# Attention of 32-step sequences: block-diagonal probabilities, or one small matmul for each sequence

**Profile.** How to read it: one execution, slowest core, us unless ns; L and a number is a source line. 1 busy time by engine, 2 the same in 40 slices (tenths; PEclk the granted TensorE clock), 3 DMA queues, 4 the chain that set the end, 5 groups by cost and what they waited for, 6 DMA issues and landing times.

```text
span 393.2 us, 17818 instructions
## 1 busy us (share of the span) xinstructions
PE 383.8 (98%) x7572; PEld 281.5 (72%) x7572; DVE 306.1 (78%) x715; ACT 237.8 (60%) x446; POOL 232.2 (59%) x179
## 2 busy tenths in 40 slices
PE   7999999999999999999999999999999999999995
PEld 3788888874766666665675665675667699888884
DVE  1566667769989868868778788698678997988886
ACT  3347666646796586586586585684677645344342
POOL 9445777757966459669669669679999600000000
PEclk9999999999999999999999999999999999999998
DMA  7491000030010001201101102100000000000000
GB/s 275 167 381 70 0 1 0 0 107 2 3 55 29 27 2 36 70 0 53 53 0 53 53 0 64 43 0 27 27 2 2 3 3 2 2 29 27 0 27 27
DMA packets 6132, 16.90 MB, mean 43 GB/s; under 512 B 992, under 2 KB 2528, under 8 KB 5728
## 3 DMA queue, kind: packets, MB, share of 16 engines
q1 hardware_dynamic: 5696, 16.45, 11.8%
q10 hardware_dynamic: 416, 0.16, 0.2%
HBM read 15.57 MB, written 1.05 MB: 42 GB/s over the span
## 4 chain that ended last, share of the span: by engine, by line
PE 80%; DVE 10%; ACT 3%; POOL 2%; DMA 2%; issue 1%; SPq 0%; DVEq 0%
PE ps_qk L405 10%; PE ps_qk L407 10%; PE ps_qk L406 10%; PE ps_s L531 7%; PE ps_o L547 6%; PE ps_s L423 6%; PE ps_o L423 4%; PE ps_s L416 4%; PE ps_o L405 3%; PE ps_o L406 3%; PE ps_o L407 3%; PE ps_s L405 3%; PE ps_s L407 3%; PE ps_s L406 3%; DMA w_gru<-w_hh_dram 2%; PE ps_o L416 2%
## 5 line engine op out<-in xcount | busy, mean ns | idle before, releaser
L1303 POOL TENSOR_TENSOR arena<-arena 128x1024 f32<-128x1024 f32 x32 | 75.6, 2364 | 45.6 <-DVE arena L985 45.4
L782 ACT COPY k_bd<-arena 32x1024 f32<-32x1024 f32 x64 | 66.8, 1045 | 5.5 <-POOL arena L1303 4.6
L981 DVE TENSOR_TENSOR arena<-ps_qk,tab 128x1024 f32<-128x1024 f32 x32 | 38.9, 1216 | 26.0 <-PE ps_qk L407 25.8
L806 ACT COPY p_bd<-turned 32x512 f32<-32x512 f32 x64 | 39.4, 616 | 25.9 <-DVE turned L1014 25.0
L405 PE MATMUL ps_qk<-hs_hi,w_lo 128*128 128x512 f16 (+2 forms) x132 | 48.9, 374 | 0.4 <-DVE hs_lo L1073 0.3
L407 PE MATMUL ps_qk<-hs_hi,w_hi 128*128 128x512 f16 (+2 forms) x132 | 48.9, 373 | 0.0
L406 PE MATMUL ps_qk<-hs_lo,w_hi 128*128 128x512 f16 (+2 forms) x132 | 48.9, 373 | 0.0
L405 PE MATMUL ps_s<-o_hi,w_lo 128*128 (+1 forms) x128 | 34.9, 273 | 0.3 <-DVE arena L1196 0.3
L405 PE MATMUL ps_o<-w_hi,hs_lo 128*128 128x256 f16 x128 | 34.9, 273 | 0.2 <-ACT v_s L799 0.2
L406 PE MATMUL ps_o<-w_lo,hs_hi 128*128 128x256 f16 x128 | 34.9, 273 | 0.0
L407 PE MATMUL ps_o<-w_hi,hs_hi 128*128 128x256 f16 x128 | 34.9, 273 | 0.0
(11 more groups left out here) (170 smaller groups left out, 1061.2 us busy)
## 6 DMA issues: line engine op xcount, KB each, us to landing
raw_qk<-w_qk_dram SPq DMA_DIRECT2D x6, 512.0 KB, 3.3
arena<-w_first_dram SPq DMA_DIRECT2D x1, 2520.0 KB, 9.8
arena<-w_first_dram SPq DMA_DIRECT2D x1, 2100.0 KB, 14.4
raw_v<-w_v_dram SPq DMA_DIRECT2D x7, 256.0 KB, 2.6
raw_o<-w_o_dram SPq DMA_DIRECT2D x7, 256.0 KB, 2.6
w_gru<-w_conv_dram SPq DMA_DIRECT2D x1, 1024.0 KB, 4.7
xT<-x_t_dram SPq DMA_DIRECT2D x1, 896.0 KB, 9.0
w_gru<-w_ih_dram SPq DMA_DIRECT2D x1, 768.0 KB, 4.5
```

What stands on the lines that cost most here:

```text
L782: last = nc.scalar.copy(k_bd[rows, :, half * BH:(half + 1) * BH, h, :], k_s[rows, :, half * BH:(half + 1) * BH, :])
L806: last = nc.scalar.copy(p_bd[part, half, :, STEPS * b:STEPS * (b + 1)], turned[part, half, :, :])
L981: nc.vector.tensor_tensor(into[:, 0].rearrange("p a b t -> p (a b) t"), src.rearrange("p a b t -> p (a b) t"), over(cos, 2 * BH), ALU.mult)
L1303: nc.gpsimd.tensor_tensor(into, both[:, 0], both[:, 1], ALU.add).then_inc(qk_rotated, 1)
```

**Old kernel.**

- time, median of 3: 394.85 us (394.43 to 395.54)
- the profiled execution: 395.04 us, its span 393.2 us
- TensorE matmul busy: 383.8 us (98%) x7572
- TensorE weight load busy: 281.5 us (72%)
- VectorE, ScalarE, GpSimd busy: 306.1, 237.8, 232.2 us
- share of TensorE in the chain that ended last: 80%
- granted TensorE clock, mean: 0.997

**Reference program.**

```python
q, k = apply_rope(q, k, pos, pos)
s = jnp.einsum('bhqd,bhkd->bhqk', q, k) * scale
s = jnp.where(causal[None, None], s, -jnp.inf)
a = jax.nn.softmax(s, axis=-1)
out = jnp.einsum('bhqk,bhkd->bhqd', a, v)      # the step that the change touches
...
return jnp.einsum('blp,hp->blh', out, Wo) + bo
```

**Patch.** The copies into `p_bd` and `p_bd` itself are gone. Each sequence's `turned` block (32 partitions, 32 columns) moves through the 32 rows of TensorE on its own partitions, with that sequence's values for one head (32x64) as weights. For each half, sequences 0 and 1 of every tile are computed, one into each bank of `ps_o`; TensorE then waits until those matmuls have ended, and sequences 2 and 3 follow in the same way. A bank now holds every second sequence and not a pair of heads, so the copies out of it are strided, and both banks are announced together. Half 1 waits for both banks at its start. The conditions on `o_split` in `project_v` change to match.

```diff
             def attend(g, half):
 
-                pe.wait_ge(prob_spread, g * 2 + (half + 1))
                 if half == 0:
                     pe.wait_ge(v_ready, g * 4 + 4)
-                for hp in range(HP):
-                    if half == 1 and attended_in(g, half) is ps_o:
-                        pe.wait_ge(o_split, g * 4 + (hp + 1))
+                elif attended_in(g, half) is ps_o:
+                    pe.wait_ge(o_split, g * 4 + 2)
+                pe.wait_ge(prob_turned, g * 2 + (half + 1))
+                for first in range(0, TILE_B, 2):
+                    if first > 0:
+                        pe.wait_ge(attended_first, g * 2 + (half + 1))
                     for tile in range(TILES_H):
-                        for e in range(2):
-                            head = 2 * hp + e
-                            mm = pe.matmul(attended_in(g, half)[HEAD_DIM * e:HEAD_DIM * (e + 1), hp, tile * P:(tile + 1) * P],
-                                           v_s[:, half * TILES_H + tile, head * HEAD_DIM:(head + 1) * HEAD_DIM],
-                                           p_bd[:, half, tile * PER_GROUP + head, :], start=True, stop=True,
-                                           skip_group_check=True)
-                    mm.then_inc(attended, 1)
+                        for head in range(PER_GROUP):
+                            hp, e = divmod(head, 2)
+                            for b in range(first, first + 2):
+                                rows = slice(STEPS * b, STEPS * (b + 1))
+                                at = (hp * TILES_H + tile) * 2 * STEPS + first // 2 * STEPS
+                                mm = pe.matmul(attended_in(g, half)[HEAD_DIM * e:HEAD_DIM * (e + 1), b % 2, at:at + STEPS],
+                                               v_s[rows, half * TILES_H + tile, head * HEAD_DIM:(head + 1) * HEAD_DIM],
+                                               turned[rows, half, tile * PER_GROUP + head, :], start=True, stop=True,
+                                               skip_group_check=True)
+                    mm.then_inc(*((attended, 2) if first > 0 else (attended_first, 1)))
...
-                nc.scalar.copy(o_hi[:, hp, half * TH:(half + 1) * TH], attended_in(g, half)[:, hp, :]).then_inc(o_headed, 1)
+                half, bank = n // 2, n % 2
+                nc.scalar.copy(part_o(o_hi, half, bank), attended_part(g, half, bank)).then_inc(o_headed, 1)
...
-            def spread_p(g, half, blocks=range(TILE_B)):
-
-                act.wait_ge(prob_turned, g * 2 + (half + 1))
-                for b in blocks:
-                    part = slice(STEPS * b, STEPS * (b + 1))
-                    last = nc.scalar.copy(p_bd[part, half, :, STEPS * b:STEPS * (b + 1)], turned[part, half, :, :])
-                if b == TILE_B - 1:
-                    last.then_inc(prob_spread, 1)
...
+                nc.vector.tensor_tensor(part_o(o_lo, half, bank), attended_part(g, half, bank), part_o(o_hi, half, bank), ALU.subtract)\
                     .then_inc(o_split, 1)
...
-            nc.gpsimd.memset(p_bd[:, :, :, :], 0.0).then_inc(pool_set, 1)
```

More of the change, by code:

```diff
@@ L158, in block_kernel @@
         turned = sb("turned", [P, 2, TILES_H * PER_GROUP, STEPS])
-        p_bd = sb("p_bd", [P, 2, TILES_H * PER_GROUP, P])
         o_hi = sb("o_hi", [P, HP, TOKENS], F16)
@@ L244, in attended_in, with attended_part, part_o @@
             return ps_s if isinstance(g, int) and (g, half) == (GROUPS - 1, 1) else ps_o
+        def attended_part(g, half, bank):
+            return attended_in(g, half)[:, bank, :].rearrange("p (h n q) -> p h n q", h=HP, q=STEPS)
+        def part_o(o, half, bank):
+            return o[:, :, half * TH:(half + 1) * TH].rearrange("p h (n a q) -> p h n a q", a=2, q=STEPS)[:, :, :, bank, :]
         def over(table, n):
@@ L267, in block_kernel @@
         k_diag_zeroed = sem("k_diag_zeroed")
-        pool_set = sem("pool_set")
         x_ready = sem("x_ready")
@@ L310, in block_kernel @@
         prob_turned = sem("prob_turned")
-        prob_spread = sem("prob_spread")
+        attended_first = sem("attended_first")
         attended = sem("attended")
@@ L512, in project_v @@
                     elif not (isinstance(j, int) and j == 0):
-                        pe.wait_ge(o_split, j * 4 + (n - 1))
+                        pe.wait_ge(o_split, j * 4)
                     for h in range(2):
@@ L792, in head_o @@
                 act.wait_ge(attended, g * 4 + (n + 1))
-                half, hp = n // 2, n % 2
-                nc.scalar.copy(o_hi[:, hp, half * TH:(half + 1) * TH], attended_in(g, half)[:, hp, :]).then_inc(o_headed, 1)
+                half, bank = n // 2, n % 2
+                nc.scalar.copy(part_o(o_hi, half, bank), attended_part(g, half, bank)).then_inc(o_headed, 1)
             def take_v(j, pairs=range(TILES // 2)):
@@ L817, in group @@
                 spread_k(g + 1, 1, late)
-                spread_p(g + 1, 0)
                 exponent(g + 1, 1)
@@ L821, in group @@
                     take_v(g + 1, range(n, n + 1))
-                    spread_p(g + 1, 1, range(n, n + 1))
                 spread_k(g + 2, 0, range(PER_GROUP))
@@ L832, in last_groups @@
                 exponent(g + 1, 0)
-                spread_p(g + 1, 0, range(1))
                 take_v(g + 1, range(1))
-                spread_p(g + 1, 0, range(1, 2))
                 take_v(g + 1, range(1, 2))
                 exponent(g + 1, 1)
-                spread_p(g + 1, 0, range(2, TILE_B))
                 take_v(g + 1, range(2, 4))
-                spread_p(g + 1, 1)
                 for n in range(4):
@@ L849, in _ @@
             take_v(0, range(2))
-            act.wait_ge(pool_set, 1)
-            spread_p(0, 0, range(TILE_B // 2))
             take_v(0, range(2, 3))
@@ L854, in _ @@
             take_v(0, range(3, 4))
-            spread_p(0, 0, range(TILE_B // 2, TILE_B))
             spread_k(1, 0, late)
-            spread_p(0, 1)
             head_o(0, 0)
@@ L1020, in tail_o @@
             def tail_o(g, n):
-                half, hp = n // 2, n % 2
+                half, bank = n // 2, n % 2
                 dve.wait_ge(o_headed, g * 4 + (n + 1))
-                cols = slice(half * TH, (half + 1) * TH)
-                nc.vector.tensor_tensor(o_lo[:, hp, cols], attended_in(g, half)[:, hp, :], o_hi[:, hp, cols], ALU.subtract)\
+                nc.vector.tensor_tensor(part_o(o_lo, half, bank), attended_part(g, half, bank), part_o(o_hi, half, bank), ALU.subtract)\
                     .then_inc(o_split, 1)
```

**Estimate beforehand.** TensorE was taken to bound the kernel where the change acts. Terms of +2.4, +4 and +3.8 us sum to +10.2, less 0.2 for the copies: 404.9 us, predicted as 405, 8 in 10 between 391 and 428.

**Outcome.** Run time went up by 3.9%.

The kernel after takes 410.48 us (median of four runs, 409.70 to 410.86) against 394.84 us before: a ratio of 1.039, interval 1.037 to 1.041, or 15.6 us more. The profiled executions have spans of 409.1 and 393.2 us, 15.9 us apart.

What follows compares the result with a forecast made beforehand.

Steps and rivals of the forecast that it cites:

- Copies off the path: ScalarE's 64 spreading copies, 39.4 us, come out; TensorE waits for almost nothing they end, so at most 1 us back.
- The pace of small pairs: In each half's attention on TensorE, weight-load and matmul pairs come 16 ns apart: 2.05 us, +0.15 a half, +2.4 us.
- The wait between the two pairs of sequences: Between first and second two sequences, TensorE empties once a half: about 0.25 us each, +4 us in all.
- Both banks at the end: Both banks finish together, so copies and subtraction chain for 2 us: +0.4 us in seven groups, about 1 last, +3.8.
- the price is how fast pairs of weight load and matmul follow each other: In the new attention's 64 matmuls a half, moved columns don't bind, as four tiles could work at once; pair pace does.
- The other side: In the attention, separate tiles overlap fully, pairs 8 ns apart, a half takes 1.0 us: 389 us; faster had chance 0.20.
- the bad side: In the attention, pairs come 27 ns apart, a half takes 3.4 us and the kernel 427 us; slower had chance 0.73.

**Why the prediction was right in direction and range, and where it missed.**

The prediction was slower, 405 us, in a range from 391 to 428. The measured 410.48 us lies in it; the forecast rise was about 10 us and the measured one 15.6. Part of that nearness is luck: terms that came out about 2 us too large hid some of an omission of about 8 us.

**The cause of the measured outcome.** Two parts of about 8 us each. The first is steady cost on TensorE, which is the limit in the attention stage: each half's attention takes 2.28 us in place of 1.90, mostly by the wait between its two bursts, and the scores with the wait behind them take 2.17 us in place of 1.88. The second is instruction supply: the new attention uses 256 instructions (128 weight loads, 128 matmuls) in 2.3 us, and where they are new to the engine it stalls, 1.98 us in the loop's first pass and 0.62 and 1.02 us in the last two groups. All three stalls end 1.4 to 1.5 us after the end of a packet of 256 instructions, and no two such packets start less than 3.3 us apart. The granted clock falls from 1.00 to 0.50 during the first stall and is 0.50 for 3.4 us behind the last. The first pass alone costs 4.88 us more than a steady one; the last stall with its slow clock costs about 2.7 us, an estimate from the 1.02 us gap and from projection matmuls 0.43 us apart in place of 0.22. With TensorE's loop written out, so that every group's instructions are new, the stall came in every group and the kernel took 416.46 us; the same edit left the kernel before at 394.93 us. With half of the attention's matmuls left out, no stall was left in the attention.

**Copies off the path: right.** The claim was that 39.4 us of ScalarE's copies give at most 1 us back. ScalarE's busy time fell by 40.4 us. Yet the first attention started 0.16 us later than before, and the part of a group from its second scores to the next attention took 17.59 us in both kernels.

**The pace of small pairs: right, a little cautious.** The prediction took 16 ns for a pair of weight load and matmul, from the 13.75 ns that pairs of the recurrent cell are apart, and added 2.4 us for it. Measured in the kernel after, 64 loads of 133 ns took 1.02 us, so the starts are (1.02 - 0.13) / 63 = 14.1 ns apart. Loads of 64 columns were 54 ns apart in the kernel before; here, where successive loads go to other rows or columns, they came four times as densely. By this, 128 pairs without a break would take 0.90 + 1.06 = 1.96 us by estimate, nearly the old 1.90: the term is worth 1.0 us over 16 halves. The undivided form wasn't run.

**The wait between the two pairs of sequences: right, slightly too small.** The term was 0.25 us a half, 4 us in all. The second burst starts 1.22 us after the first, whose 64 loads at 14.1 ns are issued in 0.90: 0.32 us, 5.1 us over 16 halves, the largest steady term. No run had the wait alone taken out, so its share is read from the timeline.

**Both banks at the end: right in kind, too large.** Both banks of the products finish together, so TensorE's next attention waits for the copies and subtractions. The term was 0.4 us a group and 1 us in the last, 3.8 in all. The scores and the wait went from 1.88 to 2.17 us, 0.29 in a steady group, about 2 us in seven. In the last group TensorE's matmuls waited for no subtraction; the copies ran under the stall of 1.02 us and the slow clock behind it. With the attention halved the wait was 0.84 us in a steady group and 2.7 us in the last, so what it costs depends on what else TensorE and VectorE have to do.

**The step that failed: "the price is how fast pairs of weight load and matmul follow each other".** The sum priced the steady state and applied it 16 times. It put at nothing, without a reason, that instructions have to arrive, and that a stall of a microsecond or two is paid again in the clock. The number of matmul instructions was in the reasoning (32 to 128 a half), but as pace and not as bytes. The steady terms that were added, 10.2 us before the 0.2 for the copies, measured about 8 (1.0, 5.1 and 2.0); the other 8 us, the stalls and the slow clock behind them, were in no term.

**The other side: not reached.** A faster kernel had a chance of 0.20, by pairs 8 ns apart and 389 us; the pairs came at 14.1 ns. Pairs 27 ns apart and 427 us, the bad side, didn't come either.

**What to carry to other kernels.**

Cutting a wide matmul into small tiles can keep the columns' time and still cost: count the instructions of the densest stretch, and look at it in a first pass or in code outside a loop, not in the steady state alone. A gap marked "issue" in the middle of a run of matmuls without a wait is the sign, an instruction packet that ends shortly before the engine goes on confirms it, and the clock behind it is part of its price. Taking 40 us of work from an engine that wasn't on the path gave nothing here, and moving one block in one engine's hand-set order needs the other engines' orders moved with it: with the output projection put between the two attentions on TensorE alone, the first pass had no stall, but the kernel took 451.8 us, 41 us more.

**What the runs showed of the hardware.**

- Code in a loop was fetched once. A pass of 66 KB ran five more times without another instruction packet, at 29.61 us each; written out, the same five passes took 30.51 to 33.02 us, 8.6 us more in all. In the first pass it was the loop that was dearer, 34.49 against 30.73 us. For this dense stretch of TensorE's code the loop was the faster form by 6.0 us in the whole kernel. Writing out a pass of 40 KB, 312 pairs in 28.6 us, changed nothing (394.93 us).
- TensorE went on 1.3 to 1.6 us after the end of an instruction packet in all 14 stalls of the attention and the scores: three in the kernel after, nine with the loop written out, two with the projection moved. In all six traces two of these packets, each of 16 KB, never start less than 3.3 us apart.
- The granted clock didn't follow the length of the gap alone. Behind gaps of 1.04 and 1.15 us it stayed at 1.00, and behind one of 1.02 us in the last group it was 0.50 for 3.4 us. Behind 1.22 us it was 0.77 and then 0.59 in the mean of two stretches; behind 1.98 us it was 0.50 for over five microseconds, in which projection matmuls went from 0.22 to 0.43 us apart. What else the engine did around these gaps differs too, so no bound between them is claimed.
- f32 weight loads of 32 rows by 64 columns followed each other 14.1 ns apart, against 54 ns for loads of 128 rows by 64 columns. The latter stood between matmuls of 128 moved columns, which were themselves 59 ns apart, so the 54 ns needn't be the load's own limit.
